# A four-layer graph network on one core: standard deviations as square root and reciprocal, softmax weights spread by SyncE, one subtraction on VectorE

## The chip, the cores and the metric

The kernel runs on one core of a Trainium2 chip. The core has five engines with a queue each: TensorE (PE in the profile; PEld are its weight loads), VectorE (DVE), ScalarE (ACT), GpSimd (POOL) and SyncE (SP, which issues DMAs and computes nothing). The metric is the time of one execution on the device in microseconds, the median over runs.

## The reference, cut to what matters

Four graph layers over 50,000 nodes of 128 features and 25,000 edges, sorted by destination, each followed by a layernorm.

```python
def _layernorm(x, axis=-1, eps=1e-05):
    m = jnp.mean(x, axis=axis, keepdims=True)
    v = jnp.var(x, axis=axis, keepdims=True)
    return (x - m) / jnp.sqrt(v + eps)
...
x = _layernorm(x + L0(x))   # mean over edges, two linear maps, relu, twice
x = _layernorm(x + L1(x))   # attention: softmax weights alpha per head, inner layernorm
x = _layernorm(x + L2(x))   # three-layer network, inner layernorm, + x
x = _layernorm(x + L3(x))   # two rounds of message network and GRU
```

In L1 the row of an edge is multiplied by the weight of each of its 8 heads, 16 features a head:

```python
alpha = e / denom[dst]
agg = jax.ops.segment_sum(h[src] * alpha[:, :, None], dst, num_segments=n)
```

And the end of the GRU: `hv = (1.0 - z) * n + z * hv`, which is n + z (hv - n).

## The kernel before, in words

The nodes are 98 groups of 512 (a quad of four 128x128 tiles), the edge slots 49 quads. Stages follow each other with a barrier between them: `prepare`, `hidden_nodes`, `sage_first`, `sage_second`, `scores`, `softmax`, `attend`, `last_nodes` and two `edge_round`s. In a stage each engine's program is written out by hand as a loop over half steps h; what belongs to group n (or to edge quad k, of which one starts every second half step) stands at a fixed lag behind it, and semaphores tie the engines together. So the order on each queue is fixed; a wait holds all that stands behind it on its engine. Two half steps are called a pair below.

Three stages normalize in every half step, with the class `Deviation`. ScalarE writes squares into `dev_square`; VectorE reduces them to `dev_var` (L651, L847, L1355); ScalarE takes the logarithm of the variance plus epsilon, then exp(-0.5 x) of it, which gives `dev_rstd`; VectorE multiplies with it. Logarithm and exponential each come with a load of ScalarE's function table:

```python
act.wait_ge(dev.var_done, h - 1)
act.activation(dev.log[h % 2][:, 0:QUAD], dev.var[h % 2][:, 0:QUAD], ACT.Ln, bias=g.eps[:, 0:1]).then_inc(dev.log_done, 1)
...
act.activation(dev.rstd[h % 2][:, :], dev.log[h % 2][:, :], ACT.Exp, scale=-0.5).then_inc(dev.rstd_done, 1)
```

- `sage_first`: TensorE makes `ps_v` (L540, L541), VectorE adds a row to give v (L655), multiplies by rstd to give x1 (L666) and v2 (L671); TensorE turns x1 (L113) and makes `ps_g` once v2 has freed the bank (L533). GpSimd gathers the rows of both edge ends (L127, eight indirect DMAs a pair) and spreads four tiles (L135).
- `sage_second`: per half step VectorE makes `out` (L861), v3 (L869) and x3 (L877); GpSimd gathers (L127), adds a row to x2 (L748) and spreads.
- `attend`: a quad's weights `alpha` and `own_alpha` are 8 rows of 512 in DRAM; GpSimd spreads each over 16 partitions, with 8 DMAs for either (L1231, L1235), four half steps ahead of their use in the multiplications msg (L1340) and self_msg (L1343). After the scan (L1362) VectorE makes v2 (L1371) and v3 (L1377), four instructions each, which need the sums `extra` that GpSimd adds up from `at_dst` (L1244) and from x2 (L1248); then meanT (L1384). In the odd half: `out3`, x2 (L1388), `rows` (L1391), `out` (both outs at L1332). GpSimd spreads `rows` to the nodes (L135). SyncE issues all other loads.
- `last_nodes`: the GRU of nodes without edges. In each half step VectorE makes cand_h (L1507), var, shifted, part (L1519), value (L1523), newT (L1527) and res (L1531). GpSimd makes `diff` = vT - cand (L1443) and the power -0.5 of the variance (L1447).

## Time and profile before

| | us |
|---|---|
| median of 3 runs (5415.62 to 5429.21) | 5424.83 |
| profiled execution | 5428.1 |
| its span | 5426.1 |
| TensorE busy in the span | 4390.3 (81%) |
| GpSimd busy | 3871.5 (71%) |
| VectorE busy | 3825.6 (71%) |
| ScalarE busy | 2973.8 (55%) |

A busy share over the whole span mixes stages that different engines fill. So the profile is read by stage: the busy time of each engine in the stage's stretch, then the timeline of one pair in which every row has its start, its length and, in brackets, how long the engine stood idle before it and who ended that. The spans of GpSimd's rows are rough, and instructions that only issue a DMA on SyncE are not counted as busy.

### The profile page before, as it was taken

What the parts mean: (1) busy time and instruction counts of PE and PEld (TensorE: products, weight loads), DVE (VectorE), ACT (ScalarE), POOL (GpSimd) and SP (SyncE); (2) the same over time, 40 slices, a digit from 0 to 9 for tenths busy, and PEclk for the clock granted to TensorE, in tenths of its full rate; (3) what the DMA queues carried; (4) which work ended last, traced back from release to release, by engine and by line L of the source; (5) the groups of instructions that cost most, each with busy time, mean ns of one, the idle gap of its engine ahead of it and who ended that gap; (6) DMA issues with size and microseconds to landing.
All of it is one profiled execution on the core that took longest, in us unless ns stands there. A gap on an engine that the chain in (4) does not pass through costs nothing. (4 is left out here: it accounts for less than half of the span.)

```text
span 5426.1 us, 63320 instructions
## 1 busy us (share of the span) xinstructions
PE 4390.3 (81%) x17634; PEld 2545.8 (47%) x17634; DVE 3825.6 (71%) x5578; ACT 2973.8 (55%) x4750; POOL 3871.5 (71%) x4105
## 2 busy tenths in 40 slices
PE   7799999677775999716766658886999996999997
PEld 4477777555553444304444434443444443444443
DVE  4588888699997666567777759996555553666665
ACT  3488888799997555407666665553222221222222
POOL 2577777488885777528999945556777775777775
PEclk9899999899998999858888879998999997999998
DMA  8677676466653777624444414443333332333331
GB/s 285 231 218 221 218 221 223 154 170 176 176 174 119 225 230 229 177 73 136 132 129 135 128 60 158 162 159 118 101 104 97 103 100 62 99 87 91 92 92 55
DMA packets 558903, 803.23 MB, mean 148 GB/s; under 512 B 97357, under 2 KB 253632, under 8 KB 558558
## 3 DMA queue, kind: packets, MB, share of 16 engines
q1 hardware_dynamic: 433415, 576.58, 33.7%
q0 software_dynamic: 121760, 219.33, 14.2%
q10 hardware_dynamic: 3383, 3.27, 0.2%
q8 instruction: 149, 2.44, 0.2%
q14 instruction: 196, 1.61, 0.1%
HBM read 513.56 MB, written 298.95 MB: 150 GB/s over the span
## 5 line engine op out<-in xcount | busy, mean ns | idle before, releaser
L127 POOL DMA_INDIRECT round_at_src<-x,of_src_s x392 | 398.1, 1016 | 119.5 <-issue 119.2
L127 POOL DMA_INDIRECT round_at_dst<-x,of_dst_s x392 | 383.7, 979 | 123.9 <-issue 118.5
L1258 PE MATMUL attend_ps_w<-w_W_uv,attend_hid 128*128 128x256 f32 x392 | 173.7, 620 | 226.2 <-ACT attend_hid L1308 226.2
L1689 ACT ACTIVATE round_hid<-round_ps_hid,cols_s 128x512 f32<-128x512 f32 x196 | 134.1, 684 | 312.8 <-PE round_ps_hid L1642 310.5
L135 POOL DMA_INDIRECT h<-first_rows,of_goal_s x196 | 226.2, 1154 | 87.3 <-issue 58.8
L1447 POOL TENSOR_TENSOR nodes_rstd<-nodes_shifted,nodes_minus_half 128x4 f32<-128x4 f32 x98 | 135.2, 1380 | 206.3 <-DVE nodes_shifted L1515 206.3
L135 POOL DMA_INDIRECT out<-round_res,of_goal_s x196 | 235.2, 1200 | 54.5 <-issue 53.3
L1231 POOL DMA_DIRECT2D attend_alpha<-alpha x392 | 192.0, 519 | 114.7 <-POOLq L37 114.7
L127 POOL DMA_INDIRECT second_at_src<-h,of_src_s x196 | 211.3, 1078 | 87.6 <-issue 51.1
L135 POOL DMA_INDIRECT x<-attend_rows,of_goal_s x196 | 205.2, 1047 | 95.4 <-issue 52.2
L1745 DVE TENSOR_TENSOR_SCAN round_total<-round_keep,round_total,round_hid 128x512 f32<-128x512 f32 x192 | 241.8, 1276 | 40.1 <-ACT round_hid L1689 32.7
L135 POOL DMA_INDIRECT x<-round_res,of_goal_s x196 | 198.8, 1014 | 87.2 <-issue 58.8
L1258 PEld LDWEIGHTS attend_ps_w<-w_W_uv,attend_hid 128*128 128x128 f32 x392 | 115.9, 309 | 291.0 <-ACT attend_hid L1308 266.8
L127 POOL DMA_INDIRECT first_at_dst<-in_x,of_dst_s x196 | 209.1, 1067 | 59.7 <-issue 59.7
L127 POOL DMA_INDIRECT scores_at_src<-x,of_src_s x196 | 193.7, 988 | 79.7 <-issue 59.5
L135 POOL DMA_INDIRECT x<-second_rows,of_goal_s x196 | 198.1, 1011 | 66.7 <-issue 52.4
L127 POOL DMA_INDIRECT first_at_src<-in_x,of_src_s x196 | 190.3, 971 | 71.1 <-issue 59.4
L127 POOL DMA_INDIRECT scores_at_dst<-x,of_dst_s x196 | 195.7, 998 | 59.7 <-issue 59.7
L1766 DVE SCALAR_TENSOR_TENSOR round_cand_h<-round_ps_h,gate_bias,round_reset 128x512 f32<-128x512 f32 x98 | 73.6, 751 | 210.3 <-ACT round_reset L1701 208.0
L1642 PE MATMUL round_ps_hid<-round_edge,w_mw1e 26*128 26x512 f32 x392 | 220.6, 642 | 0.0
L787 PE MATMUL second_ps<-second_hid,w_W 128*128 128x512 f32 x196 | 112.7, 658 | 131.3 <-ACT second_hid L816 130.9
L1640 PE MATMUL round_ps_hid<-round_dstT,w_mw 128*128 128x512 f32 x392 | 213.3, 626 | 0.0
(380 smaller groups left out, 14556.0 us busy)
## 6 DMA issues: line engine op xcount, KB each, us to landing
x<-first_x SPq DMA_DIRECT2D x196, 256.0 KB
hidden_xT<-in_xT SPq DMA_DIRECT2D x98, 256.0 KB, 4.3
h<-hidden_h POOLq DMA_DIRECT2D x98, 256.0 KB, 4.7
first_xT<-in_xT SPq DMA_DIRECT2D x98, 256.0 KB, 3.0
second_x<-x SPq DMA_DIRECT2D x98, 256.0 KB, 4.0
x<-second_x SPq DMA_DIRECT2D x98, 256.0 KB
scores_x_in<-x SPq DMA_DIRECT2D x98, 256.0 KB
x<-scores_x SPq DMA_DIRECT2D x98, 256.0 KB, 4.2
```

The lines of the kernel that those rows point to most:

```text
L127: pool.indirect_dma_start(out=rows[:, u, :], out_offset=None, in_=table, in_offset=bass.IndirectOffsetOnAxis(ap=index[:, QUAD * n + u:QUAD ...
L135: pool.indirect_dma_start(out=table, out_offset=bass.IndirectOffsetOnAxis(ap=goal[:, QUAD * n + u:QUAD * n + u + 1], axis=0), in_=rows[:, ...
L787: pe.matmul(ps_2[:, :], g.w["W2"][:, :], hid1[n % 2][:, :], start=True, stop=True).then_inc(summed2, 1)
L1231: pool.dma_start(alpha[k % 3][m * HEAD_DIM:(m + 1) * HEAD_DIM, :], g.alpha[m:m + 1, slots(k)].broadcast_to([HEAD_DIM, GROUP])).then_inc(al ...
L1258: last = pe.matmul(psum[:, j, :, :], columns[:, j * P:(j + 1) * P], weights[:, :, :], start=True, stop=True)
L1447: pool.tensor_tensor(rstd[:, n % 3, :], shifted[:, n % 3, :], minus_half[:, :], ALU.pow).then_inc(rstd_done, 1)
L1640: pe.matmul(ps_hid[m][:, :], w1[:, t, 0, c], dstT[k % 4][:, :], start=True, stop=False)
L1642: pe.matmul(ps_hid[m][:, :], w1e[:, t, c], edge[k % 2][:, :], start=False, stop=True).then_inc(hid_summed, 1)
L1689: act.activation(hid[k % 2][m][:, :], ps_hid[m][:, :], ACT.Relu, bias=g.col[:, c:c + 1]).then_inc(hid_done, 1)
L1745: dve.tensor_tensor_scan(total[k % 2][m][:, :], keep[k % 3][:, :], hid[k % 2][m][:, :], first, ALU.mult, ALU.add).then_inc(totalled, 1)
L1766: dve.scalar_tensor_tensor(cand_h[n % 2][:, :], ps_h[:, :], bias[:, t, 3:4], reset[n % 2][:, :], ALU.add, ALU.mult).then_inc(cand_h_done, 1)
```

## The change

Three edits.

First, in `sage_first`, `sage_second` and `attend`, ScalarE writes the square root of variance plus epsilon (`dev_std`), and VectorE takes its reciprocal right before the first use of rstd. Second, in `attend`, the weights are loaded by SyncE with one DMA for `alpha` and one for `own_alpha` per quad, behind the load of `keep`; the loads on GpSimd are gone. Third, in `last_nodes`, `diff` is computed by VectorE, behind cand_h.

```diff
@@ sage_first, ScalarE (L596)
                     act.wait_ge(s.var_done, h - 1)
-                    act.activation(s.log[h % 2][:, :], s.var[h % 2][:, :], ACT.Ln, bias=g.eps[:, 0:1]).then_inc(s.log_done, 1)
-                    act.wait_ge(s.log_done, h - 1)
-                    act.activation(s.rstd[h % 2][:, :], s.log[h % 2][:, :], ACT.Exp, scale=-0.5).then_inc(s.rstd_done, 1)
+                    act.activation(s.std[h % 2][:, :], s.var[h % 2][:, :], ACT.Sqrt, bias=g.eps[:, 0:1]).then_inc(s.std_done, 1)
@@ sage_first, VectorE (L661)
                 if 1 < h:
+                    dve.wait_ge(dev.std_done, h - 1)
+                    dve.reciprocal(dev.rstd[h % 2][:, :], dev.std[h % 2][:, :]).then_inc(dev.rstd_done, 1)
                     dve.wait_ge(dev.rstd_done, h - 1)
...
@@ attend, SyncE (L1211)
+        def of_heads(table, k):
+            return table[:, slots(k)].unsqueeze(1).broadcast_to([HEADS, HEAD_DIM, GROUP])
...
                     sp.dma_start(keep[k % 3][:, :], g.keep_row[:, slots(k)].broadcast_to([P, GROUP])).then_inc(keep_here[k % 3], 16)
+                    need(sp, msg_done, k - 2)
+                    sp.dma_start(alpha[k % 3][:, :], of_heads(g.alpha, k)).then_inc(alpha_here[k % 3], 16)
+                    need(sp, self_done, k - 2)
+                    sp.dma_start(own_alpha[k % 3][:, :], of_heads(g.own_alpha, k)).then_inc(own_here[k % 3], 16)
@@ attend, GpSimd (L1225)
-            def load_weights(k):
-                need(pool, msg_done, k - 2)
-                for m in range(HEADS):
-                    pool.dma_start(alpha[k % 3][m * HEAD_DIM:(m + 1) * HEAD_DIM, :], g.alpha[m:m + 1, slots(k)].broadcast_to([HEAD_DIM, GROUP])
-                                   ).then_inc(alpha_here[k % 3], 16)
...
-                if (k := at(h, -4)) is not None:
-                    load_weights(k)
@@ last_nodes, GpSimd (L1440)
-                if ok(n := h - 3):
-                    pool.wait_ge(cand_done, n + 1)
-                    need(pool, part_done, n - 2)
-                    pool.tensor_tensor(diff[n % 3][:, :], vT[n % 5][:, :], cand[n % 3][:, :], ALU.subtract).then_inc(diff_done, 1)
@@ last_nodes, VectorE, behind cand_h (L1507)
+                if ok(n := h - 3):
+                    dve.wait_ge(cand_done, n + 1)
+                    need(dve, part_done, n - 2)
+                    dve.tensor_tensor(diff[n % 3][:, :], vT[n % 5][:, :], cand[n % 3][:, :], ALU.subtract).then_inc(diff_done, 1)
```

`sage_second` and `attend` change like `sage_first`, with two square roots where they had two logarithms (their epsilons differ). The waits on `log_done` become waits on `std_done`, and the multiplications wait for one DMA where they waited for eight.

GpSimd in attend, one quad in the middle of the stage: spreads of `rows`, the weights, the two additions. Before:

```order
L135 DMA x<-attend_rows,of_goal_s 50176x128 x4
L1231 DMA attend_alpha<-alpha 16x512 x8
L1235 DMA attend_own_alpha<-own_alpha 16x512 x8
L1248 TENSOR_TENSOR attend_extra<-attend_x,row 128x512
L1244 TENSOR_TENSOR attend_extra<-attend_at_dst,row 128x512
L135 DMA x<-attend_rows,of_goal_s 50176x128 x4
```

After:

```order
L135 DMA x<-attend_rows,of_goal_s 50176x128 x4
L1243 TENSOR_TENSOR attend_extra<-attend_x,row 128x512
L1239 TENSOR_TENSOR attend_extra<-attend_at_dst,row 128x512
L135 DMA x<-attend_rows,of_goal_s 50176x128 x4
L1243 TENSOR_TENSOR attend_extra<-attend_x,row 128x512
L1239 TENSOR_TENSOR attend_extra<-attend_at_dst,row 128x512
```

The sixteen DMAs between spreads and additions are gone; the additions follow the spreads at once.

VectorE in attend, the even half of a pair (scan, v2, v3, meanT) and the start of the odd one. Before:

```order
L1355 TENSOR_REDUCE attend_dev_var<-attend_dev_square 128x8
L1362 SCALAR_TENSOR_TENSOR attend_total<-attend_keep,attend_total,attend_msg 128x512
L1371 SCALAR_TENSOR_TENSOR attend_v<-attend_out,attend_dev_rstd,attend_extra 128x128 x4
L1377 SCALAR_TENSOR_TENSOR attend_v<-attend_out,attend_dev_rstd,attend_extra 128x128 x4
L1384 TENSOR_TENSOR attend_meanT<-attend_total,attend_self_msg 128x512
L1355 TENSOR_REDUCE attend_dev_var<-attend_dev_square 128x8
L1332 TENSOR_TENSOR attend_out<-attend_ps_w,pair 128x1024
L1388 TENSOR_TENSOR attend_x<-attend_v,attend_dev_rstd 128x512
```

After:

```order
L1348 TENSOR_REDUCE attend_dev_var<-attend_dev_square 128x8
L1355 SCALAR_TENSOR_TENSOR attend_total<-attend_keep,attend_total,attend_msg 128x512
L1361 RECIPROCAL attend_dev_rstd<-attend_dev_std 128x8
L1366 SCALAR_TENSOR_TENSOR attend_v<-attend_out,attend_dev_rstd,attend_extra 128x128 x4
L1372 SCALAR_TENSOR_TENSOR attend_v<-attend_out,attend_dev_rstd,attend_extra 128x128 x4
L1379 TENSOR_TENSOR attend_meanT<-attend_total,attend_self_msg 128x512
L1348 TENSOR_REDUCE attend_dev_var<-attend_dev_square 128x8
L1325 TENSOR_TENSOR attend_out<-attend_ps_w,pair 128x1024
L1361 RECIPROCAL attend_dev_rstd<-attend_dev_std 128x8
L1383 TENSOR_TENSOR attend_x<-attend_v,attend_dev_rstd 128x512
```

A reciprocal has come between the scan and v2, and between out3 and x2.

VectorE in the last nodes, one half step. Before:

```order
L1507 SCALAR_TENSOR_TENSOR nodes_cand_h<-nodes_ps_h,gate_bias,nodes_reset 128x512
L1512 TENSOR_REDUCE nodes_var<-nodes_square 128x4
L1515 TENSOR_SCALAR nodes_shifted<-nodes_var 128x4
L1519 TENSOR_TENSOR nodes_part<-nodes_diff,nodes_update 128x512
L1523 TENSOR_TENSOR nodes_value<-nodes_ps_o,nodes_x_in 128x512
```

After:

```order
L1498 SCALAR_TENSOR_TENSOR nodes_cand_h<-nodes_ps_h,gate_bias,nodes_reset 128x512
L1503 TENSOR_TENSOR nodes_diff<-nodes_vT,nodes_cand 128x512
L1507 TENSOR_REDUCE nodes_var<-nodes_square 128x4
L1510 TENSOR_SCALAR nodes_shifted<-nodes_var 128x4
L1514 TENSOR_TENSOR nodes_part<-nodes_diff,nodes_update 128x512
```

`diff` stands between cand_h and the reduction; newT and res follow as before.

## Rows read from the trace of the kernel before

**Rows 1.** Busy time by stage: first sage, second sage, attend, last nodes (columns in the first line)
```profile
core 0: us, PE busy (x) PEld busy (x) DVE busy (x) ACT busy (x) POOL busy (x), PEclk, DMA share, GB/s
197.00:1056.00 859.00, 759.33 (x5292) 627.02 (x5292) 696.99 (x1086) 681.27 (x1053) 625.56 (x588) 0.97 0.66 207
1057.00:1742.00 685.00, 508.59 (x2156) 343.94 (x2156) 617.68 (x889) 632.83 (x1053) 533.84 (x490) 0.93 0.57 166
2406.00:3211.00 805.00, 530.61 (x1470) 323.41 (x1470) 574.92 (x892) 544.23 (x873) 707.93 (x1078) 0.82 0.44 125
3220.00:3722.00 502.00, 406.81 (x1764) 232.72 (x1764) 478.09 (x686) 285.78 (x491) 277.93 (x197) 0.98 0.45 154
```

**Rows 2.** Timeline of attend, GpSimd, one pair: start, us, engine, line, operation, tiles, count
```profile
2800.56 3.94 POOL L1231 DMA_DIRECT2D attend_alpha<-alpha  x8
...
2808.28 1.31 POOL L1248 TENSOR_TENSOR attend_extra<-attend_x,row 128x512 f32<-128x512 f32 x1
...
2810.99 1.04 POOL L135 DMA_INDIRECT x<-attend_rows,of_goal_s  x1 [0.18 <-issue]
...
2816.06 3.94 POOL L1231 DMA_DIRECT2D attend_alpha<-alpha  x8
```

**Rows 3.** Timeline of attend, VectorE, the same pair
```profile
2810.91 1.19 DVE L1371 SCALAR_TENSOR_TENSOR attend_v<-attend_out,attend_dev_rstd,attend_extra 128x128 f32<-128x128 f32 x4 [3.28 <-POOL attend_extra L1244]
...
2817.20 0.69 DVE L1388 TENSOR_TENSOR attend_x<-attend_v,attend_dev_rstd 128x512 f32<-128x512 f32 x1 [0.94 <-ACT attend_dev_rstd L1304]
```

**Rows 4.** Waits, attend from 2500 to 3100: total us, times, longest
```profile
DVE attend_v L1371 <- POOL attend_extra L1244: 114.7, 36, 3.6
```

**Rows 5.** Timeline of the last nodes, GpSimd (two rows), then VectorE
```profile
3501.07 1.39 POOL L1447 TENSOR_TENSOR nodes_rstd<-nodes_shifted,nodes_minus_half 128x4 f32<-128x4 f32 x1 [2.08 <-DVE nodes_shifted L1515]
3502.43 1.49 POOL L1443 TENSOR_TENSOR nodes_diff<-nodes_vT,nodes_cand 128x512 f32<-128x512 f32 x1
...
3502.11 0.68 DVE L1527 TENSOR_TENSOR nodes_newT<-nodes_part,nodes_cand 128x512 f32<-128x512 f32 x1
3502.71 1.76 DVE L1531 TENSOR_TENSOR nodes_res<-nodes_value,nodes_rstd 128x512 f32<-128x512 f32 x1
...
3507.65 1.76 DVE L1531 TENSOR_TENSOR nodes_res<-nodes_value,nodes_rstd 128x512 f32<-128x512 f32 x1
```

**Rows 6.** Timeline of the first sage stage, TensorE (two rows), then VectorE
```profile
903.21 0.66 PE L113 MATMUL first_ps_t<-ident,first_x 128*128 128x128 f32 x4 [0.49 <-DVE first_x L666]
...
911.94 0.38 PE L533 MATMUL first_ps_g<-w_own_uv,first_x1T 128*128 128x128 f32 x1 [0.34 <-DVE first_v L671]
...
910.16 0.69 DVE L666 TENSOR_TENSOR first_x<-first_v,first_dev_rstd 128x512 f32<-128x512 f32 x1 [0.74 <-ACT first_dev_rstd L601]
```

**Rows 7.** Second sage stage: a wait from 1100 to 1700, and the page's group of gathers
```profile
DVE second_v L869 <- ACT second_dev_rstd L812: 37.2, 91, 0.5
...
L127 POOL DMA_INDIRECT second_at_src<-h,of_src_s x196 | 211.3, 1078 | 87.6 <-issue 51.1
```

**Rows 8.** Groups of instructions on ScalarE: the table loads at one of six lines
```profile
L1300 ACT ACT_TABLE_LOAD x106 | 136.0, 1283 | 1.9
```

**Rows 9.** Groups of instructions on VectorE: the two reciprocals
```profile
L1170 DVE RECIPROCAL soft_peak<-soft_total 128x1568 f32<-128x1568 f32 x1 | 10.0, 9953 | 0.0
...
L253 DVE RECIPROCAL prep_run_share<-prep_run_count 128x196 f32<-128x196 f32 x1 | 1.4, 1378 | 0.0
```

**Rows 10.** Timeline of the first sage stage's end, VectorE
```profile
1036.38 1.13 DVE L671 SCALAR_TENSOR_TENSOR first_v<-first_ps_g,first_dev_rstd,first_extra 128x128 f32<-128x128 f32 x4 [1.90 <-ACT first_dev_rstd L601]
```

**Rows 11.** Timeline of attend's last pairs, VectorE (two rows), then GpSimd
```profile
3144.75 0.68 DVE L1391 TENSOR_TENSOR attend_rows<-attend_v,attend_dev_rstd 128x512 f32<-128x512 f32 x1
...
3151.05 3.46 DVE L1371 SCALAR_TENSOR_TENSOR attend_v<-attend_out,attend_dev_rstd,attend_extra 128x128 f32<-128x128 f32 x4 [0.98 <-ACT attend_dev_rstd L1304]
...
3151.05 1.29 POOL L1248 TENSOR_TENSOR attend_extra<-attend_x,row 128x512 f32<-128x512 f32 x1
```

**Rows 12.** Timeline of the second sage stage's end, GpSimd
```profile
1680.07 2.19 POOL L748 TENSOR_TENSOR second_extra<-second_x,row 128x512 f32<-128x512 f32 x1 [1.47 <-DVE second_v L869]
```

More of the change, by code:

```diff
@@ L432, in __init__ @@
         self.var = [ph.sb(f"{name}_var{b}", [P, count * QUAD]) for b in range(depth)]
-        self.log = [ph.sb(f"{name}_log{b}", [P, count * QUAD]) for b in range(depth)]
+        self.std = [ph.sb(f"{name}_std{b}", [P, count * QUAD]) for b in range(depth)]
         self.rstd = [ph.sb(f"{name}_rstd{b}", [P, count * QUAD]) for b in range(depth)]
         self.squared = [ph.sem(f"{name}_squared{k}") for k in range(count)]
-        self.var_done, self.log_done, self.rstd_done = (ph.sem(f"{name}_{n}") for n in ("var_done", "log_done", "rstd_done"))
+        self.var_done, self.std_done, self.rstd_done = (ph.sem(f"{name}_{n}") for n in ("var_done", "std_done", "rstd_done"))
     def tiles(self, h, k):
@@ L808, in _ @@
                     two = 2 * QUAD
-                    act.activation(dev.log[h % 2][:, 0:two], dev.var[h % 2][:, 0:two], ACT.Ln, bias=g.eps[:, 0:1]).then_inc(dev.log_done, 1)
-                    act.activation(dev.log[h % 2][:, two:], dev.var[h % 2][:, two:], ACT.Ln, bias=g.eps[:, 1:2]).then_inc(dev.log_done, 1)
-                    act.wait_ge(dev.log_done, 2 * (h - 1))
-                    act.activation(dev.rstd[h % 2][:, :], dev.log[h % 2][:, :], ACT.Exp, scale=-0.5).then_inc(dev.rstd_done, 1)
+                    act.activation(dev.std[h % 2][:, 0:two], dev.var[h % 2][:, 0:two], ACT.Sqrt, bias=g.eps[:, 0:1]).then_inc(dev.std_done, 1)
+                    act.activation(dev.std[h % 2][:, two:], dev.var[h % 2][:, two:], ACT.Sqrt, bias=g.eps[:, 1:2]).then_inc(dev.std_done, 1)
                 if ok(n := h - 2):
@@ L864, in _ @@
                 if 1 < h:
+                    dve.wait_ge(dev.std_done, 2 * (h - 1))
+                    dve.reciprocal(dev.rstd[h % 2][:, :], dev.std[h % 2][:, :]).then_inc(dev.rstd_done, 1)
                     dve.wait_ge(dev.rstd_done, h - 1)
@@ L1226, in _ @@
         def _(pool):
-            def load_weights(k):
-                need(pool, msg_done, k - 2)
-                for m in range(HEADS):
-                    pool.dma_start(alpha[k % 3][m * HEAD_DIM:(m + 1) * HEAD_DIM, :], g.alpha[m:m + 1, slots(k)].broadcast_to([HEAD_DIM, GROUP])
-                                   ).then_inc(alpha_here[k % 3], 16)
-                need(pool, self_done, k - 2)
-                for m in range(HEADS):
-                    pool.dma_start(own_alpha[k % 3][m * HEAD_DIM:(m + 1) * HEAD_DIM, :],
-                                   g.own_alpha[m:m + 1, slots(k)].broadcast_to([HEAD_DIM, GROUP])).then_inc(own_here[k % 3], 16)
             for h in range(-4, halves):
-                if (k := at(h, -4)) is not None:
-                    load_weights(k)
                 if (k := at(h, 1)) is not None:
@@ L1299, in _ @@
                     act.wait_ge(dev.var_done, h - 1)
[L1300 removed]
+                    act.activation(dev.std[h % 2][:, 0:QUAD], dev.var[h % 2][:, 0:QUAD], ACT.Sqrt, bias=g.eps[:, 0:1]).then_inc(dev.std_done, 1)
                     e = h % 2
[L1302 to L1304 removed]
+                    act.activation(dev.std[h % 2][:, QUAD:], dev.var[h % 2][:, QUAD:], ACT.Sqrt, bias=g.eps[:, e:e + 1]).then_inc(dev.std_done, 1)
                 if (k := at(h, 6)) is not None:
@@ L1336, in _ @@
                 if (k := at(h, 0)) is not None:
-                    landed(dve, alpha_here, k, 16 * HEADS)
+                    landed(dve, alpha_here, k)
                     dve.wait_ge(a_summed, k + 1)
@@ L1366, in _ @@
                 if 1 < h:
+                    dve.wait_ge(dev.std_done, 2 * (h - 1))
+                    dve.reciprocal(dev.rstd[h % 2][:, :], dev.std[h % 2][:, :]).then_inc(dev.rstd_done, 1)
                     dve.wait_ge(dev.rstd_done, h - 1)
```

12 lines of the change are left out of this document (4 added, 8 removed).

## The prediction, made before the result was known

> **What bounds the kernel now.** I read the busy time of the four stages that the change touches first [rows 1]. A column to look at there is which engine is nearly full: TensorE in the first sage stage (759 of 859 us), ScalarE, VectorE and GpSimd alike in the second, GpSimd in attend (708 of 805), VectorE in the last-nodes stage (478 of 502). A full column is only a hint, so for each stage I then read a pair of half steps in the timeline and asked who waits for whom.
>
> Attend is GpSimd's. In [rows 2] one pair takes 15.50 us (2800.56 to 2816.06): 16 small loads of softmax weights 7.72, two additions 2.71, four spreads 5.07, and no row shows a wait. VectorE waits for it: its v2 stood idle 3.28 us for POOL's addition [rows 3], and such waits came 36 times in 600 us, 114.7 us together [rows 4]. VectorE also lost 0.94 us per pair to ScalarE's rstd [rows 3].
>
> The last-nodes stage is VectorE's. It repeats every 4.94 us (3502.71 to 3507.65) and 1.76 of that is one multiplication, `res`, while newT, of the same shape and with both operands in SBUF too, takes 0.68 [rows 5]. Ahead of `res` POOL began `diff`, 1.49 us long; `res` ends 0.55 after `diff` does. So the two exclude each other, and `res` waits inside its own row for POOL.
>
> The first sage stage is a loop of TensorE and VectorE: TensorE waits 0.49 for x1 and, in the other half, 0.34 for v2, and that v2 stands behind a 0.74 us wait for ScalarE's rstd [rows 6]. In the second, VectorE waited for rstd in 91 halves, 37.2 us, while POOL's own rows show short gaps between its DMAs and next to no waits [rows 7]. ScalarE's two table loads per half (1283 ns each) [rows 8] are long, but most of their time lies beside VectorE's work; what counts is the wait that is left.
>
> **Part 1, square root and reciprocal.** Per half the two loads (313 halves, some 803 us of ScalarE), the exponential and its hand-over go; a reciprocal on VectorE comes. The built order has 6 loads left, so that ScalarE cannot bound these stages. What the reciprocal costs is not shown for 8 or 12 columns. Two rows bound it [rows 9]: 9953 ns for 1568 columns, 1378 for 196. That is 6.25 ns a column and 153 ns fixed, so 0.23 us for 12 and 0.20 for 8. Upper bound: it never falls under 1.38. I take 0.2, since the line through two sizes fits the start cost of other small instructions; a lower bound is the 0.15 fixed. It stands where VectorE waited for rstd, the deviation being long there, and it partly overlaps its neighbour; I charge 0.16 where it replaces a wait and 0.26 where no wait stood.
>
> First sage stage: in the odd half 0.74 of wait becomes 0.16, v2 is 0.57 earlier, and TensorE's gap (0.34 shown, 0.50 with the 0.16 by which its rows normally overlap) closes. In the even half there was no wait; the reciprocal now lies between v and x1, for which TensorE waits, and costs 0.26. Net -0.24 per pair, 49 pairs: **-12**. The ends per pair are -0.50 and +0.26: -25 to +13.
>
> Second: 0.41 per half (37.2/91) becomes 0.16, -0.5 per pair for VectorE, -24 in all. But POOL has hardly a pause: eight indirect DMAs of 1078 ns with 0.3 between [rows 7] and two additions of about 1.25 make 13.5, which is the pair time. Some of that 1078 is time blocked by VectorE, so it can shrink a little when VectorE's work shifts. Between 0 and -24 I take **-10**.
>
> At the end of each stage little is in flight and every half waits 1.90 us for rstd [rows 10]; after, a 0.3 us square root, a 0.2 us reciprocal and the hand-overs, some 0.65. About 7 halves a stage, three stages, 1.25 each: **-27**.
>
> **Part 2, weights spread by SyncE.** POOL loses 7.72 of 15.50 us per pair, so it stops being the bound at 7.8. SyncE issues two DMAs instead, behind `keep`, before the load of `at_dst`. Their waits (msg and self of two pairs back) are over before the wait of `keep` that stands ahead of them, so nothing behind them is held. They are asked for four halves ahead of use, and the bytes are the same.
>
> What is late next is VectorE itself. Its pair, without the waits of 3.28 and 0.94 [rows 3], is 15.50 - 4.22 = 11.28; two reciprocals make 11.6. But POOL, now punctual, does its two additions at a fixed distance from `rows`. The last pairs before the drain, which had no loads left, show this [rows 11]: `rows` ends at 3145.43, and the additions, behind the four spreads, start at +5.62, one of some 1.3 us after the other. v2 started at the same moment, after 0.98 of wait for rstd; after the change it starts at +4.80. v2 and v3 together last 2.2 us, to +7.0, so the additions at +5.62 fall into them, and a shorter pair doesn't change that, since both distances run from `rows`. The price is in the same rows: v2 took 3.46 instead of 1.19 [rows 3, 11], 2.27 more. Pair: 11.6 + 2.3 = 13.9, and 38 pairs (49 without the first ten and the last) save 1.6 each: **-61**. The first pairs save about 1 each, the stage's first multiplications no longer queue behind POOL's loads, and the last loaded pair is shorter: **-17** together.
>
> **Part 3, the difference on VectorE.** The pair of POOL and VectorE is separated: `res` falls from 1.76 to 0.69 (-1.07) and VectorE gets a subtraction of 0.69 that starts the next row after 0.60. 4.94 - 1.09 + 0.60 = 4.45; its operand is finished in the half before, so no wait comes. TensorE's 407 us over 98 groups (4.15 each) [rows 1] stay just under. 94 steady groups: **-46**. POOL's power remains; it lasts to 3502.46 and newT, which starts inside it, isn't stretched [rows 5], which is why I don't expect it to block `res`. If it blocked `res` for as long as `diff` does now, each group would cost 0.60 more than before, +59 instead of -46.
>
> **The sum.** -12 -10 -27 -61 -17 -46 = -173. The profiled execution took 5428.1 us, with a span of 5426.1: 5255. The median of the runs is 3.3 lower than it: **5252**.
>
> **Rivals.** (a) *Attend without the collision, 5165.* If POOL's additions wait until v3 and meanT are through, VectorE loses nothing, and the additions then run beside a reduction and an addition from PSUM, which were never stretched. Pair 11.6, another 2.3 x 38 = -87. For it: in [rows 12] an addition of POOL that started inside two back-to-back multiplications of VectorE took 2.19 instead of 1.3, so it waited through both. Against it: v2 and v3 are eight instructions of 0.34, with gaps, and in [rows 11] they lost. The Trainium skill says (SBUF — State Buffer, Who interferes with whom) that a VectorE instruction with two SBUF inputs and a GpSimd instruction that reads SBUF exclude each other, and that issue order decides. By that rule POOL enters after the VectorE instruction under way, the forecast's 13.9; the 2.19 row is not in line with it.
> (b) *The port keeps giving back, 5329.* The first two stages gain nothing (+22) and `res` stays stretched by the power half the time, which takes back about 55. For: POOL had no slack in the second stage. Against: each wait named above ends at rstd.
> (c) *Slower: the reciprocal doesn't shrink, 5517.* If it costs its 1.38 of 196 columns also at 8 or 12, some 310 calls cost 1.15 more, most on VectorE's path where it is the bound, about 0.85 of each on average: +265. From about 0.75 us a call the kernel is slower than before. Against it: the two sizes differ by nearly their columns' ratio, which leaves no large fixed part.
> (d) *Loads still in attend's way, 5313.* SyncE's two new DMAs land late or hold at_dst, and attend gains nothing of the 61.
>
> **How the numbers follow.** Forecast 50%, own range 5215 to 5295. (a) 23%, (b) 10%, (d) 8%, (c) 3%, and 6% for what I did not see, half of it faster than (a). The range takes in (a), (b) and (d) with the second stage's ends: 5150 to 5330. A measurement of this kernel tells some 0.3% (16 us) from no change. Faster by more than that: 0.93; within: 0.03; slower: 0.04.
>
> **What would show it.** In the trace of after: no table load inside the stages; a reciprocal of about 0.2 us; `res` at 0.69 and groups of last nodes every 4.45 us; attend pairs of 13.9 us, with a v2 or v3 row stretched by 2.3 beside L1239 and L1243, and POOL waiting for `rows`; first-stage pairs of 16.28 instead of 16.52. Pairs of 11.6 mean (a); a `res` above 1 us or sage stages unchanged (b); reciprocals near 1 us (c); VectorE's msg waiting for a DMA (d).

## The result, and the profile after

| | median, us | runs | profiled execution, span |
|---|---|---|---|
| before | 5423.61 | 5415.62 to 5429.21 | 5426.1 |
| after | 5290.49 | 5289.81 to 5294.14 | 5292.3 |

Both rows are of four runs. The ratio is 0.9757, with a 95% interval of 0.974 to 0.9774: 133 us faster. The forecast was 5252 us with a range of 5150 to 5330, and 5215 to 5295 for its own case. The time lies inside both ranges, 38 us above the forecast, and the traces below show the case to be the forecast's own.

Busy time by stage in the kernel after (same columns as [rows 1]; each stretch is cut at the stage's first and last instruction):

```profile
core 0: us, PE busy (x) PEld busy (x) DVE busy (x) ACT busy (x) POOL busy (x), PEclk, DMA share, GB/s
198.00:1035.00 837.00, 748.51 (x5292) 626.14 (x5292) 715.47 (x1190) 404.04 (x742) 615.78 (x588) 0.98 0.69 213
1036.00:1714.00 678.00, 508.90 (x2156) 316.58 (x2156) 659.37 (x992) 360.32 (x745) 534.83 (x490) 0.97 0.58 167
2373.00:3108.00 735.00, 503.98 (x1470) 301.13 (x1470) 695.98 (x998) 255.93 (x556) 319.55 (x294) 0.87 0.47 137
3116.00:3585.00 469.00, 407.60 (x1764) 233.03 (x1764) 443.41 (x784) 305.61 (x491) 135.75 (x99) 0.98 0.49 165
```

Against [rows 1], ScalarE lost about 277, 273 and 288 us in the three stages that square and divide, and GpSimd 388 in attend. Neither number comes back in a stage's length. From first to last instruction the stages went 859.1 to 836.1, 685.5 to 678.2, 804.7 to 734.0 and 501.0 to 468.5: 23, 7, 71 and 32 us. In attend VectorE is busy 121 us more than before, far more than its new reciprocals (19.6 us) can be. That is the line to follow. One pair there, VectorE and then GpSimd (start, us, engine, line):

```profile
2809.89 0.68 DVE L1386 TENSOR_TENSOR attend_rows<-attend_v,attend_dev_rstd 128x512 f32<-128x512 f32 x1
...
2815.14 0.17 DVE L1361 RECIPROCAL attend_dev_rstd<-attend_dev_std 128x8 f32<-128x8 f32 x1
2815.35 4.05 DVE L1366 SCALAR_TENSOR_TENSOR attend_v<-attend_out,attend_dev_rstd,attend_extra 128x128 f32<-128x128 f32 x4
2819.32 1.13 DVE L1372 SCALAR_TENSOR_TENSOR attend_v<-attend_out,attend_dev_rstd,attend_extra 128x128 f32<-128x128 f32 x4
2820.37 0.68 DVE L1379 TENSOR_TENSOR attend_meanT<-attend_total,attend_self_msg 128x512 f32<-128x512 f32 x1
```

```profile
2811.35 0.99 POOL L135 DMA_INDIRECT x<-attend_rows,of_goal_s  x1 [7.05 <-DVE attend_rows L1386]
...
2815.22 0.98 POOL L135 DMA_INDIRECT x<-attend_rows,of_goal_s  x1 [0.30 <-issue]
2816.19 1.31 POOL L1243 TENSOR_TENSOR attend_extra<-attend_x,row 128x512 f32<-128x512 f32 x1
2817.41 1.30 POOL L1239 TENSOR_TENSOR attend_extra<-attend_at_dst,row 128x512 f32<-128x512 f32 x1
```

GpSimd now waits 7.05 us a pair for `rows`, where [rows 2] had no wait. `rows` ends at 2810.57, and the additions start 5.62 later, to the hundredth where they were forecast. v2 takes 4.05 us instead of the 1.19 of [rows 3], while v3 (1.13) is as before. The waits of 3.28 and 0.94 are gone, and VectorE waits only for the stage's first two loads of weights, as it did before. The pair is 14.40 to 14.41 us, forecast 13.9.

Of the table loads [rows 8], six single ones are left in the whole kernel. The new reciprocals by line (count, busy us, mean ns, idle before), to be held against [rows 9]:

```profile
L661 DVE RECIPROCAL first_dev_rstd<-first_dev_std 128x12 f32<-128x12 f32 x104 | 22.8, 219 | 2.6 <-ACT first_dev_std L599 2.6
...
L864 DVE RECIPROCAL second_dev_rstd<-second_dev_std 128x12 f32<-128x12 f32 x103 | 21.9, 213 | 2.2 <-ACT second_dev_std L810 2.2
...
L1361 DVE RECIPROCAL attend_dev_rstd<-attend_dev_std 128x8 f32<-128x8 f32 x106 | 19.6, 185 | 5.0 <-ACT attend_dev_std L1297 5.0
```

Last nodes, VectorE, against [rows 5]: `res` takes 0.68 and no longer 1.76, and the group is 4.59 us (value 3403.46 to 3408.05), forecast 4.45. Note the start of value: 0.73 after that of `part`, where its neighbours follow after 0.60.

```profile
3403.46 0.69 DVE L1518 TENSOR_TENSOR nodes_value<-nodes_ps_o,nodes_x_in 128x512 f32<-128x512 f32 x1
3404.07 0.68 DVE L1522 TENSOR_TENSOR nodes_newT<-nodes_part,nodes_cand 128x512 f32<-128x512 f32 x1
3404.67 0.68 DVE L1526 TENSOR_TENSOR nodes_res<-nodes_value,nodes_rstd 128x512 f32<-128x512 f32 x1
3405.27 0.74 DVE L1498 SCALAR_TENSOR_TENSOR nodes_cand_h<-nodes_ps_h,gate_bias,nodes_reset 128x512 f32<-128x512 f32 x1
3405.93 0.68 DVE L1503 TENSOR_TENSOR nodes_diff<-nodes_vT,nodes_cand 128x512 f32<-128x512 f32 x1
...
3407.32 0.69 DVE L1514 TENSOR_TENSOR nodes_part<-nodes_diff,nodes_update 128x512 f32<-128x512 f32 x1
3408.05 0.69 DVE L1518 TENSOR_TENSOR nodes_value<-nodes_ps_o,nodes_x_in 128x512 f32<-128x512 f32 x1
```

### The profile page after: what moved, and what is told of

It reads as the page before. It is cut to its first block and busy times, and to the rows that moved or that the text cites. A ratio compares the mean times of both kernels' runs of the same rounds, so it can differ in the third digit from the quotient of the medians.

```text
span 5292.3 us, 62010 instructions
## 1 busy us (share of the span) xinstructions
PE 4358.9 (82%) x17634; PEld 2497.6 (47%) x17634; DVE 3972.0 (75%) x5989; ACT 2155.0 (41%) x3813; POOL 3331.4 (63%) x3223
## 5 line engine op out<-in xcount | busy, mean ns | idle before, releaser
L1253 PE MATMUL attend_ps_w<-w_W_uv,attend_hid 128*128 128x256 f32 x392 | 150.2, 550 | 158.9 <-ACT attend_hid L1301 158.9
L127 POOL DMA_INDIRECT first_at_dst<-in_x,of_dst_s x196 | 222.7, 1136 | 59.9 <-issue 59.9
L135 POOL DMA_INDIRECT h<-first_rows,of_goal_s x196 | 200.4, 1023 | 81.3 <-issue 58.5
L1253 PEld LDWEIGHTS attend_ps_w<-w_W_uv,attend_hid 128*128 128x128 f32 x392 | 101.7, 272 | 218.5 <-ACT attend_hid L1301 199.5
L1636 PE MATMUL round_ps_hid<-round_srcT,w_mw 128*128 128x512 f32 x392 | 202.4, 598 | 0.0
L792 PE MATMUL second_ps_u<-w_W_uv,second_hid 128*128 128x256 f32 x784 | 187.1, 382 | 2.9 <-DVE second_out L859 2.9
```

The costliest lines, as they stand in the source:

```text
L127: pool.indirect_dma_start(out=rows[:, u, :], out_offset=None, in_=table, in_offset=bass.IndirectOffsetOnAxis(ap=index[:, QUAD * n + u:QUAD ...
L135: pool.indirect_dma_start(out=table, out_offset=bass.IndirectOffsetOnAxis(ap=goal[:, QUAD * n + u:QUAD * n + u + 1], axis=0), in_=rows[:, ...
L792: last = pe.matmul(ps_u[:, j, :, :], hid2[n % 2][:, j * P:(j + 1) * P], g.w["W3_uv"][:, :, :], start=True, stop=True)
L1253: last = pe.matmul(psum[:, j, :, :], columns[:, j * P:(j + 1) * P], weights[:, :, :], start=True, stop=True)
L1636: pe.matmul(ps_hid[m][:, :], w1[:, t, 1, c], srcT[k % 2][:, :], start=False, stop=False)
```

## Experiments: each part alone

Three kernels carry one part of the diff each, nothing else. Ratios, with their 95% intervals in brackets, are against the kernel before on the same chip; stage lengths are us from first to last instruction. The kernel before took 5421.70, 5438.23, 5428.44 and 5424.24 us (medians) on the four chips of these runs, so a difference of 10 us between medians of two experiments says little, and such steps are read from ratios and from stage lengths.

**Square root and reciprocal alone.**

> The kernel before with the square root and reciprocal alone; weights and difference stay on GpSimd. Theory (each wait is worth what ends last at it): the two sage stages gain what the whole change gave them, 23 and 7 us; attend's steady pairs stay at 15.50 us, because GpSimd is full there and VectorE's 0.94 us wait for rstd only turns into a longer wait for GpSimd's addition (3.28 to about 4.0); attend's drained halves give some 8. Sum -38, about 5386 us. Rival (a wait removed from VectorE is a wait gained): attend pairs 14.9 us, 38 x 0.6 = 23 us more, about 5363 us.

Measured: 5371.68 us, ratio 0.9901 (0.9885 to 0.9918). The sage stages are 836.1 and 679.0, as in the whole change. Attend is 787.5, 17 shorter, but its steady pairs are 15.48 to 15.51 us as before, so nearly all of the 17 lies at its start and its end, twice what I gave them. VectorE in a steady pair:

```profile
2777.81 0.17 DVE L1366 RECIPROCAL attend_dev_rstd<-attend_dev_std 128x8 f32<-128x8 f32 x1
2781.96 1.19 DVE L1371 SCALAR_TENSOR_TENSOR attend_v<-attend_out,attend_dev_rstd,attend_extra 128x128 f32<-128x128 f32 x4 [3.97 <-POOL attend_extra L1244]
```

The wait for GpSimd grew from 3.28 [rows 3] to 3.97. The rival, by which a wait removed is time gained, falls: behind a full GpSimd the faster deviation is worth nothing in a steady pair.

**Weights on SyncE alone.**

> The kernel before with the softmax weights spread by SyncE alone; the logarithm and exponential and the difference on GpSimd stay. Theory (collision): GpSimd starts its two additions 5.62 us after rows ends, as before the drain; v2 starts 4.78 + 0.98 of rstd wait = 5.76 after it, so inside them, and stands until both are over (8.1 after rows): VectorE's pair is 15.50 - 3.28 = 12.22 plus 1.9 to 2.9 of that, 14.1 to 15.1 us. 38 pairs save 0.4 to 1.4 each, with the first pairs and the start some 15 more: 5355 to 5395 us. So the rstd wait and the collision overlap in attend, and the two edits are worth less apart than together or the other way round. Rival (no collision as long as v2 and the additions do not start in this order): pair 12.2 us, about 5285 us.

Measured: 5419.24 us, ratio 0.9993 (0.9983 to 1.0003). No gain that can be told, 24 us above my 5395: attend 801.3, pairs 15.46 to 15.47. GpSimd's busy time in the stage fell from 707.93 to 318.01 us, and it waits 8.11 us a pair. VectorE:

```profile
2811.21 3.45 DVE L1366 SCALAR_TENSOR_TENSOR attend_v<-attend_out,attend_dev_rstd,attend_extra 128x128 f32<-128x128 f32 x4 [0.98 <-ACT attend_dev_rstd L1299]
2814.58 1.13 DVE L1372 SCALAR_TENSOR_TENSOR attend_v<-attend_out,attend_dev_rstd,attend_extra 128x128 f32<-128x128 f32 x4
```

The 3.28 of waiting is replaced by a 0.98 wait for rstd, which had lain inside it, and by some 2.27 inside the row (3.45 against 1.19): 15.50 - 3.28 + 0.98 + 2.27 = 15.47. My sum left out the 0.98, although the text named it. The collision itself came as described. The rival of 12.2 us falls.

**Difference on VectorE alone.**

> The kernel before with the last-nodes difference on VectorE alone. Theory: the other stages are untouched, res falls from 1.76 to 0.69 us, the groups repeat every 4.59 us as in the whole change, and the stage gives 32 us: about 5391 us. Rival (the 4.59 instead of the forecast 4.45 comes from the other edits, such as the code or table state left by them): groups of 4.45 us, 46 us, about 5378 us.

Measured: 5387.83 us, ratio 0.9934 (0.9917 to 0.995); last nodes 467.7, `res` 0.68, groups 4.59. So this part stands by itself, and the 4.59 is its own.

By medians the parts are worth 50, 2 and 34 us, together 86. The whole is worth 133. The missing 47 are in attend: by stage lengths the two parts gave 17 and 3 there apart, and 71 together. Each of the two parts there uncovers what the other removes.

## Experiments: the collision in attend

**The additions moved.** GpSimd gets one wait more and nothing else is changed:

```
+                if (k := at(h, 0)) is not None:
+                    pool.wait_ge(mean_done, k + 1)
                 if (k := at(h, 1)) is not None:
                     landed(pool, rows_here, k)
```

> The changed kernel, with one wait more on GpSimd in attend: its two additions of a pair wait until VectorE's meanT is done, so that they no longer start in v2 and v3. Theory (v2 is stretched by the additions and by nothing else): v2's four instructions take 1.2 us instead of 4.04, the additions run beside the variance and the addition from PSUM, which are not stretched, and the pair is 14.41 - 2.86 = 11.55 us; some 42 pairs save 2.8, -120 us, about 5170 us. Rival 1 (VectorE must give GpSimd 2.6 us of port time wherever the additions stand): other VectorE rows grow instead and the pair stays near 14.4 us, 5290 us. Rival 2 (another engine's loop is just below): pairs of 12.5 to 13.5 us with a new wait shown for TensorE or ScalarE.

Measured: 5176.63 us, ratio 0.9518 (0.9502 to 0.9534); attend 617.2; a pair takes, but for one, either 11.51 or 11.92, on average 11.69. One pair, VectorE, then GpSimd:

```profile
2782.91 1.14 DVE L1368 SCALAR_TENSOR_TENSOR attend_v<-attend_out,attend_dev_rstd,attend_extra 128x128 f32<-128x128 f32 x4
2783.97 1.13 DVE L1374 SCALAR_TENSOR_TENSOR attend_v<-attend_out,attend_dev_rstd,attend_extra 128x128 f32<-128x128 f32 x4
2785.02 0.69 DVE L1381 TENSOR_TENSOR attend_meanT<-attend_total,attend_self_msg 128x512 f32<-128x512 f32 x1
2785.85 1.22 DVE L1350 TENSOR_REDUCE attend_dev_var<-attend_dev_square 128x8 f32<-128x1024 f32 x1
2786.99 1.22 DVE L1327 TENSOR_TENSOR attend_out<-attend_ps_w,pair 128x1024 f32<-128x1024 f32 x1
```

```profile
2785.79 1.26 POOL L1245 TENSOR_TENSOR attend_extra<-attend_x,row 128x512 f32<-128x512 f32 x1 [2.04 <-DVE attend_meanT L1381]
2787.01 1.27 POOL L1241 TENSOR_TENSOR attend_extra<-attend_at_dst,row 128x512 f32<-128x512 f32 x1
```

The same two additions now lie beside a reduction with one SBUF operand and an addition whose other operand is in PSUM. Neither is stretched (1.22 and 1.22, as in the kernel after), nor are the additions. v2 is back at 1.14. One added wait gives 117 us in the stage, close to what the whole change brought. Rival 1 (a debt of port time that must be paid somewhere) falls, and so does rival 2 with its pairs of 12.5 to 13.5. Another loop does stand right below, though: in the pairs of 11.92 VectorE's second `out` waits 0.26 for TensorE's `ps_u`.

The changed kernel holds the same test once by itself, without the added wait. Around 2843 its spreads came late (GpSimd, then VectorE):

```profile
2843.41 1.43 POOL L135 DMA_INDIRECT x<-attend_rows,of_goal_s  x1 [2.24 <-issue]
...
2847.82 1.32 POOL L1243 TENSOR_TENSOR attend_extra<-attend_x,row 128x512 f32<-128x512 f32 x1
```

```profile
2844.17 1.14 DVE L1366 SCALAR_TENSOR_TENSOR attend_v<-attend_out,attend_dev_rstd,attend_extra 128x128 f32<-128x128 f32 x4
...
2849.61 1.32 DVE L1383 TENSOR_TENSOR attend_x<-attend_v,attend_dev_rstd 128x512 f32<-128x512 f32 x1
```

The additions started behind v2, v3 and meanT, v2 took 1.14, and this one pair took 11.49 us where its neighbours take 14.41. The price went to x2, a multiplication of two SBUF operands, which took 1.32 instead of 0.69 beside the second addition.

**The same without the faster deviation.** The kernel before, with the weights on SyncE and the same added wait:

> The kernel before with the weights spread by SyncE, and GpSimd's two additions of attend behind meanT; logarithm and exponential and the difference on GpSimd stay. Theory (what an edit is worth is what ends last at its wait): without the collision VectorE's pair is 15.50 - 3.28 (its wait for GpSimd) + 0.98 (the wait for rstd that lay inside it) = 13.20 us, the 2.27 us that the collision cost in the run with the weights alone gone. Some 40 pairs save 2.3, about 97 us with the stage's start: 5325 us or a ratio of 0.982. By the same sums the square root and reciprocal are then worth 13.2 - 11.6 = 1.6 us a pair, against nothing where GpSimd is full and 1.06 with the collision. Rival (the weights gave nothing because another engine holds the pair at 15.47): 15.4 us, ratio 1.00.

Measured: 5344.21 us, ratio 0.9853 (0.9837 to 0.987); attend 722.5, pairs 13.65. The collision is gone, v2 at 1.14, so the rival falls, but 13.20 was 0.45 too good. VectorE:

```profile
2818.51 1.14 DVE L1368 SCALAR_TENSOR_TENSOR attend_v<-attend_out,attend_dev_rstd,attend_extra 128x128 f32<-128x128 f32 x4 [1.29 <-ACT attend_dev_rstd L1301]
...
2824.75 0.69 DVE L1385 TENSOR_TENSOR attend_x<-attend_v,attend_dev_rstd 128x512 f32<-128x512 f32 x1 [0.89 <-ACT attend_dev_rstd L1301]
```

In the shorter pair the wait for rstd is 1.29 and no longer 0.98. Of the remaining 0.14, 0.11 stands ahead of the second `out`, which starts 0.72 after `rows` where it was 0.61; what holds it there was not resolved. With the collision out of the way, square root and reciprocal are worth 13.65 - 11.69 = 2.0 us a pair; with it 15.47 - 14.41 = 1.06; behind a full GpSimd 0.

**The reciprocal twice.** In every half of the three stages

```
+                    dve.reciprocal(dev.spare[:, :], dev.std[h % 2][:, :])
                     dve.reciprocal(dev.rstd[h % 2][:, :], dev.std[h % 2][:, :]).then_inc(dev.rstd_done, 1)
```

> The changed kernel with every deviation's reciprocal done twice on VectorE, the first time into a tile that nobody reads. Theory: first sage stage, a loop of TensorE and VectorE: +0.2 us in the half where TensorE waits for x1, up to 0.2 in the other, +10 to +20 us. Second sage stage is bound by GpSimd's DMAs and additions: pairs stay at 13.24 us, 0 us. Attend: v2 ends when GpSimd's additions end, whenever it starts, so the reciprocal ahead of v2 is free and only the one ahead of x2 costs: pairs 14.41 + 0.2 = 14.6 us, +8 us. Sum +18 to +28 us over the changed kernel, 5308 to 5318 us. Rival (VectorE is the bound in all three, and its small instructions cost their 0.2 us each time): 313 x 0.2 = +60 us, 5350 us, with second pairs at 13.65 us and attend pairs at 14.8 us.

Measured: 5305.6 us, ratio 0.9785 (0.9769 to 0.9801), 15 us over the changed kernel. Pairs: first sage 16.41 instead of 16.21, second 13.33 instead of 13.24, attend 14.48 instead of 14.41. Theory (+18 to +28) and rival (+60) were both too dear, since the second of two costs less than one alone:

```profile
2765.71 0.17 DVE L1364 RECIPROCAL attend_dev_spare<-attend_dev_std 128x8 f32<-128x8 f32 x1
2765.80 0.15 DVE L1365 RECIPROCAL attend_dev_rstd<-attend_dev_std 128x8 f32<-128x8 f32 x1
```

They start 0.09 apart. The row of v2 shrank to 3.98 (from 4.05) as it started later: its end hangs on GpSimd, as the theory said, and the call ahead of v2 is free. For the second stage a step of 0.09 is too small to tell the theories apart.

## Experiments: the last nodes and the second stage

**ScalarE's order in the last nodes.** In the changed kernel ScalarE's copy to vT stands behind its sigmoid `update`, which waits for TensorE's `ps_z`; TensorE's next transposes wait for vT, since `ps_v` is a single bank. ScalarE, then TensorE:

```profile
3404.32 0.69 ACT L1479 ACTIVATE nodes_update<-nodes_ps_z,gate_bias 128x512 f32<-128x512 f32 x1 [1.06 <-PE nodes_ps_z L1461]
3404.91 0.58 ACT L1484 COPY nodes_vT<-nodes_ps_v 128x512 f32<-128x512 f32 x1
```

```profile
3405.63 0.63 PE L113 MATMUL nodes_ps_v<-ident,nodes_v_in 128*128 128x128 f32 x4 [0.49 <-ACT nodes_vT L1484]
```

The edit puts the copy ahead:

```
-                    act.wait_ge(z_summed, n + 1)
-                    need(act, part_done, n - 2)
-                    act.activation(update[n % 3][:, :], ps_z[n % 2][:, :], ACT.Sigmoid, bias=bias[:, t, 1:2]).then_inc(update_done, 1)
                 if ok(n := h):
                     act.wait_ge(turned, n + 1)
...
                     act.copy(vT[n % 5][:, :], ps_v[0][:, :]).then_inc(vT_done, 1)
+                if ok(n := h - 1):
+                    act.wait_ge(z_summed, n + 1)
+                    need(act, part_done, n - 2)
+                    act.activation(update[n % 3][:, :], ps_z[n % 2][:, :], ACT.Sigmoid, bias=bias[:, t, 1:2]).then_inc(update_done, 1)
```

> The changed kernel, in the last-nodes stage ScalarE copies vT ahead of the update's sigmoid instead of behind it. Theory (the 4.59 us are a loop TensorE z - ScalarE update - ScalarE vT - TensorE's next transposes, since ps_v is a single bank): the copy no longer waits for z, the loop falls to TensorE's own 4.1 us, and VectorE's instructions bound the group at the forecast's 4.45 us: 94 x 0.14 = -13 us, about 5277 us. Rival (VectorE's value waits for ps_o only because newT is late on VectorE): the order on ScalarE changes nothing, 4.59 us, 5290 us.

Measured: 5281.25 us, ratio 0.9711 (0.9695 to 0.9727); last nodes 454.8 instead of 468.5, groups 4.46 to 4.47. The counter-test leaves ScalarE alone and exchanges two instructions of VectorE:

```
-                if ok(n := h - 4):
-                    dve.wait_ge(new_turned, n + 1)
-                    landed(dve, x_here, n)
-                    dve.tensor_tensor(value[n % 3][:, :, :], in_tiles(ps_o[n % 2]), x_in[n % 4][:, :, :], ALU.add).then_inc(value_done, 1)
                 if ok(n := h - 3):
                     dve.wait_ge(part_done, n + 1)
                     need(dve, new_turned, n - 2)
                     dve.tensor_tensor(newT[n % 3][:, :], part[n % 3][:, :], cand[n % 3][:, :], ALU.add).then_inc(newT_done, 1)
+                if ok(n := h - 4):
+                    dve.wait_ge(new_turned, n + 1)
+                    landed(dve, x_here, n)
+                    dve.tensor_tensor(value[n % 3][:, :, :], in_tiles(ps_o[n % 2]), x_in[n % 4][:, :, :], ALU.add).then_inc(value_done, 1)
```

> The changed kernel, in the last-nodes stage VectorE computes newT ahead of value instead of behind it, so that newT is 0.6 us earlier and value meets ps_o 0.6 us later. Theory (loop of TensorE and ScalarE): groups stay at 4.59 us, 5290 us; VectorE's wait only moves to another row. Rival (value's wait for ps_o is the bound): 4.45 us, about 5277 us.

Measured: 5293.78 us, ratio 0.9735 (0.9719 to 0.9751); last nodes 468.5, groups 4.59. VectorE's pause is now ahead of newT (`part` 3404.39, newT 3405.11). So the pause that a row of VectorE shows was only the place where the loop of the other two engines touched it, and not the bound.

**Both moves together.**

> The changed kernel with both moves, GpSimd's additions of attend behind meanT and ScalarE's vT ahead of update in the last nodes. They touch different stages with a barrier between, so they should add: 5170 - 13 = 5157 us by the two theories. If either falls, its part is missing here too.

Measured: 5157.92 us, ratio 0.9487 (0.9471 to 0.9504); attend 616.4, last nodes 454.5. The two moves add.

**The second sage stage** kept 13.24 us a pair, where VectorE's own instructions need 12.39 (the stage's last two pairs). In every pair one v3 is long beside GpSimd's additions (VectorE, then GpSimd):

```profile
1412.46 1.99 DVE L869 SCALAR_TENSOR_TENSOR second_v<-second_out,second_dev_rstd,second_extra 128x128 f32<-128x128 f32 x4
```

```profile
1411.00 2.50 POOL L748 TENSOR_TENSOR second_extra<-second_x,row 128x512 f32<-128x512 f32 x2
1413.67 1.15 POOL L135 DMA_INDIRECT x<-second_rows,of_goal_s  x1 [0.17 <-issue]
```

Its four instructions take 1.99, 0.85 more than where no addition lies beside them. The kernel before had this collision too, but only in part of its pairs. From 1100 to 1650 us, 25 of its 83 v3s were long (1.6 to 1.7), against 41 of 83 in the changed kernel (2.0), and its pairs took either 12.9 or 13.4 to 13.5 us. In a pair of 12.9 the wait for rstd let v3 start only as the additions ended (VectorE, then GpSimd, kernel before):

```profile
1407.82 1.14 DVE L869 SCALAR_TENSOR_TENSOR second_v<-second_out,second_dev_rstd,second_extra 128x128 f32<-128x128 f32 x4 [0.49 <-ACT second_dev_rstd L812]
```

```profile
1405.44 2.50 POOL L748 TENSOR_TENSOR second_extra<-second_x,row 128x512 f32<-128x512 f32 x2
```

Two runs on the changed kernel load one engine each:

```
+                    for b in range(3):
+                        dve.reciprocal(dev.spare[b][:, :], dev.std[h % 2][:, :])
```

> The changed kernel with three more reciprocals of 12 columns on VectorE in every half of the second sage stage, into tiles that nobody reads. In the run with one more, each cost about 0.1 us behind its neighbour; three in each of two halves are 0.6 us a pair. Both engines look full there in the changed kernel: GpSimd shows no wait, and VectorE is busy 547 of 550 us, but 0.85 us a pair of that is one v3 row stretched beside an addition of GpSimd. Theory (GpSimd sets the 13.24 us, and the stretched row is VectorE's slack in disguise): the pair grows by less than 0.2 us, stage +0 to +10 us. Rival (VectorE sets it): +0.6 us, pairs of 13.85, stage +29 us.

Measured: 5309.08 us, ratio 0.9782 (0.9765 to 0.9798); the stage 693.0 instead of 678.2, pairs 13.48 to 13.57. The three more take 0.39 and 0.38 us together, and move what follows by 0.31 each, 0.62 a pair; the pair grew by some 0.26. That is neither theory's number. The long v3, which now starts later, took 1.73 and no longer 1.99, and gave back 0.26 of the 0.62.

```
+                for b in range(4):
+                    pool.memset(spare[b][:, :], 0.0).then_inc(spare_done, 1)
```

> The changed kernel with four memsets of 4 columns on GpSimd in every pair of the second sage stage, behind the two additions, into tiles that nobody reads. What one costs on GpSimd is read from its row; take it as m. Theory (GpSimd sets the pair): the pair grows by all four, 4 m, unless the shift moves the additions off a stretched row. Rival (VectorE sets it, GpSimd follows): the pair stays at 13.24 us as long as 4 m is under some 0.4 us.

Measured: 5289.27 us, ratio 0.9742 (0.9726 to 0.9758), stage 677.8, pairs 13.22 to 13.26. Four memsets take 0.20 us together, and the pair did not grow. The DMA behind them fell from 1.15 to 1.02 and ended 3.82 after the additions' start, as without the memsets, so GpSimd too had time in its rows that was not its own work.

So neither engine alone seems to set the pair: both are nearly full, and each has time in its rows that goes when the other shifts. If so, the place of the additions must matter, and the last run moves one of the two behind the spreads (on top of both moves):

```
-                for n in (2 * k - 4, 2 * k - 3):
-                    if ok(n):
-                        add_beta(n)
+                if ok(2 * k - 4):
+                    add_beta(2 * k - 4)
                 if 0 <= (m := k - 4) < edges:
...
+                if ok(2 * k - 3):
+                    add_beta(2 * k - 3)
```

> The kernel with both moves (attend's additions behind meanT, vT ahead of update), and in the second sage stage GpSimd's second addition of a pair behind the four spreads instead of ahead of them. Theory (GpSimd sets the pair there: eight DMAs every 1.29 us and two additions of 1.22 are 12.8 us, the rest up to 13.24 is what collisions with VectorE add): the two additions meet other rows of VectorE, and the pair moves between 12.8 and 13.7 us, stage -22 to +22 us; VectorE's unloaded pair of 12.39 us is the floor. Rival (the order does not matter, since the overlap is the same work on the same port): 13.24 us, 5158 us.

Measured: 5142.17 us, ratio 0.9475 (0.946 to 0.9491); second stage 662.8 instead of 677.7, steady pairs 12.69 to 12.80 for most of the stage. v3's rows are:

```profile
1401.91 1.42 DVE L870 SCALAR_TENSOR_TENSOR second_v<-second_out,second_dev_rstd,second_extra 128x128 f32<-128x128 f32 x4
...
1408.67 1.17 DVE L870 SCALAR_TENSOR_TENSOR second_v<-second_out,second_dev_rstd,second_extra 128x128 f32<-128x128 f32 x4
```

1.42 and 1.17, not 1.99 and 1.14. The rival, that order does not matter, falls. The theory's lower end of 12.8 was not a floor for GpSimd, since 12.72 was reached. The last two pairs rose from 12.39 to 15.38 and 14.15, which gives back some 5 us, and stayed so. This is the fastest kernel of the study, 148 us (of 5290) under the changed one, with the same work and only its order changed.

## Why the prediction was right, and where its sizes were not

The case was the forecast's own: the collision is there, `res` is free of GpSimd's power, VectorE's waits for rstd are gone from the steady pairs, and no load of weights holds one. But three of four stages gave less than forecast, and the total, 133 for a forecast of 173, lies only 5 us inside the upper end of the forecast's own range (5290 of 5295). The forecast's terms by stage, in us, where drained halves are the half steps at a stage's end with little in flight:

| stage | forecast | measured | what made the difference |
|---|---|---|---|
| first sage, with drained halves | -21 | -23 | pair from 16.52 to 16.21, forecast 16.28 |
| second sage, with drained halves | -19 | -7 | pairs were 13.22 on average, now 13.24 |
| attend, with drained halves | -87 | -71 | pair 14.41, forecast 13.9 |
| last nodes | -46 | -32 | group 4.59, forecast 4.45 |

**Reciprocal.** The line through two sizes gave 0.23 and 0.20 us; the rows say 0.219, 0.213 and 0.185. Extrapolating from 196 columns to 8 held, and rival (c) with its 1.38 us is refuted. A second one in a row costs 0.09.

**First sage stage.** The mechanism stands: from 300 to 970 us TensorE's waits for v2 came 81 times, 29.3 us, before and 41 times, 15.6 us, after, so one of two gaps closed. The one for x1 grew from 20.1 to 30.7 us over 41 pairs, 0.26 each, as priced. The pair fell by 0.31 where 0.24 was forecast; the other 0.07 was not traced.

**Second sage stage.** The step "between 0 and -24 I take -10" failed: in steady pairs nothing came. VectorE's waits for rstd turned into a stretched v3: long in 25 of 83 halves before, in 41 of 83 after. The reason given there (GpSimd has hardly a pause) was half of it; the runs that load either engine point to a mutual hold, and the last run shows that the order of GpSimd's work moves the pair. The 13.5 summed up there was only the longer of two pair times: pairs of 12.9 and of 13.4 to 13.5 alternated, 13.22 on average.

**Attend.** Place and time of the collision were right to 0.01 us (+5.62), its price was not. I took 2.27 from [rows 11], a v2 that started at the same moment as the additions, and carried it over to a v2 that starts 0.8 earlier. But v2 does not lose a fixed time. It is held until both additions are over: v2 ended 0.95 after them in the run with the weights alone (2814.66 against 2813.71) and 0.69 after in the changed kernel (2819.40 against 2818.71), whose v2 had started 0.84 ahead of them. Starting early bought 0.26 of it, the step from one of v2's four instructions to the next: one got through ahead of the hold. The rest became more stretch, 2.86 in place of 2.27. That is 0.59 a pair over the 38 pairs of the forecast, 22 us. The start and end of the stage gave back a few. The same error by its other side: in the part on SyncE I credited 61 us to the weights. Alone they are worth 2.

**The collision's rule.** The prediction set the Trainium skill's rule (SBUF — State Buffer, Who interferes with whom: a VectorE instruction with two SBUF inputs and a GpSimd instruction that reads SBUF exclude each other, and issue order decides) beside rival (a), in which GpSimd waits and VectorE loses nothing. Exclusion agrees with the traces for the additions: they hold v2, and in the run with the added wait, beside a one-input reduction and an addition from PSUM, nothing is held. For GpSimd's power of 4 columns no hold shows: newT, with two SBUF operands, takes its usual 0.68 at 3404.07, and the power's row lasts to 3404.29.

```profile
3402.90 1.39 POOL L1438 TENSOR_TENSOR nodes_rstd<-nodes_shifted,nodes_minus_half 128x4 f32<-128x4 f32 x1 [3.20 <-DVE nodes_shifted L1510]
```

Issue order doesn't describe the rows in full. Of v2's four instructions (the line's instructions from 2812 to 2822: shortest, median, longest in ns, first and last start)

```profile
L1366 DVE SCALAR_TENSOR_TENSOR attend_v<-attend_out,attend_dev_rstd,attend_extra x4: 339/345/3254, 2815.3 to 2819.1; 128x128 f32<-128x128 f32 x4
```

one takes 3.25 us. It is the second, which started at 2815.62, 0.57 ahead of the addition's row; by issue order it should have been through at 2815.96. GpSimd's spans are rough, so that it is the row's start that is off, and not the rule, isn't excluded. Rival (a)'s time of 5165 fits a kernel that moves the additions (5176.63), and not the one that was forecast.

**Last nodes.** `res` came out (0.69 forecast, 0.68), as did the 0.60 for `diff`, and the power does not hold it. The step that failed is that TensorE's 4.15 us a group "stay just under": its busy time was under the group's, but its loop with ScalarE, over update and vT, was 4.59. I had compared a sum of busy time where a cycle of waits had to be added up. With ScalarE's order changed the forecast's 4.45 is there (4.46 to 4.47). In the aside on the power, 0.60 over the 94 groups is +56 and not +59.

**Drained halves.** 1.90 us of wait [rows 10] became waits of 0.37 (first sage) and 0.55 (second) with a reciprocal of 0.23 behind them, so 0.60 and 0.78 for a forecast of 0.65.

## What to carry to other kernels

When work is taken from the engine that others wait for, ask where its remaining instructions will now start, and what lies beside them; here the weights alone moved 390 us off GpSimd and gained 2. One added wait shortened attend by 79 us behind the weights alone (801.3 to 722.5), and by 117 behind the whole change. What an edit is worth depends on the others around it: the same square root was worth 0, 1.06 or 2.0 us a pair. And an engine's busy sum under the period is no proof that it doesn't set the period: add up the loop it stands in, engine by engine.

## What the runs showed of the hardware

- GpSimd's hold on VectorE can begin before the row of its addition does, as far as GpSimd's rough rows tell. In the pair above, the addition stood queued behind a spread that ended at 2816.20, and VectorE's instruction of 2815.62 was already held. In 43 pairs of the changed kernel the held instruction started 0.41 to 0.59 ahead of the addition's row, and ended 0.16 after the second addition in every one. Spreads alone don't hold v2: in the run with the added wait it took 1.14 beside one. What of GpSimd's work takes hold that early no run here shows.
- Two additions of GpSimd without a pause between them hold VectorE over both (2.5 us), with nothing of v2 between.
- Four memsets of 4 columns cost GpSimd 0.20 us, a power of the same 4 columns 1.39.
- The granted clock in attend, as a mean over the stage, rose as its pairs got shorter: 0.82 [rows 1], 0.87 after, and 0.91 with the additions moved:

```profile
2365.00:2983.00 618.00, 458.31 (x1470) 281.17 (x1470) 573.01 (x998) 258.23 (x556) 321.26 (x294) 0.91 0.56 163
```

TensorE's busy time for the same 1470 matmuls fell from 530.61 to 458.31 us with it. What the stage gained by that no run separates: VectorE waited little there, 3.4 us for TensorE's `ps_u` from 2500 to 2900.
